# New order of calls on four engines, new PSUM banks and fewer waits in a fused decoder layer

## The diff under test

The order of the calls changes in the lists of all four engines, and with it the PSUM bank that most calls use, and the waits for a bank to come free. Waits of TensorE for loads and for prepared constants are made once, at the first call that needs them, not at every call. The products of the layer are the same; `keep_warm` goes from 32 products to 18 (11, 3, 4, 4, 8, 2 to 11, 2, 4, 1). Between the `...` lines, the lists are reordered in the same manner.

```diff
             build_picker()
             rstd(0, 0)
             heads_outside_dims(0, 0)
+            rstd(0, 1)
+            eps_group(1)
             heads_outside_dims(1, 1)
             cast_identity()
-            build_ident64()
-            eps_group(1)
-            eps_group(2)
-            rstd(0, 1)
             rstd(0, 2)
             rstd(0, 3)
+            build_ident64()
             mask(0, 0)
+            tap_diagonals(0)
             mask(0, 1)
-            tap_diagonals(0)
+            mask(1, 0)
             tap_diagonals(1)
+            mask(1, 1)
...
+            mask(3, 1)
+            rstd(1, 1)
             tap_diagonals(5)
+            rstd(1, 2)
+            rstd(1, 3)
+            rstd(2, 0)
             tap_diagonals(6)
+            rstd(2, 1)
+            rstd(2, 2)
             tap_diagonals(7)
-            mask(2, 0)
-            mask(2, 1)
-            split_bias()
-            rstd(1, 0)
-            rstd(1, 1)
-            mask(3, 0)
-            mask(3, 1)
-            rstd(1, 2)
-            rstd(2, 0)
-            rstd(2, 1)
-            rstd(1, 3)
-            rstd(2, 2)
             rstd(2, 3)
...
             heads_outside_dims(0, 1)
+            xn1T_copy(0, 4)
             heads_outside_dims(1, 0)
-            xn1T_copy(0, 4)
-            k_copy(0, 5)
-            xn1T_copy(1, 4)
-            xn1T_copy(2, 6)
+            xn1T_copy(1, 5)
+            k_copy(0, 6)
+            k_copy(1, 5)
             square(0, 0, 0)
             square(0, 0, 1)
-            k_copy(1, 6)
-            xn1T_copy(3, 5)
-            k_copy(2, 7)
+            xn1T_copy(2, 5)
             square(1, 1, 0)
             square(1, 1, 1)
-            k_copy(3, 5)
-            v_copy(0, 7)
-            v_copy(1, 6)
+            v_copy(0, 4)
+            k_copy(2, 7)
+            xn1T_copy(3, 5)
             square(1, 0, 0)
             square(1, 0, 1)
-            sum_weights(1)
+            v_copy(1, 6)
...
             build_pick()
-            build_head_mask()
             stats(0, 0)
-            build_eps()
             moments(0, 0)
+            norm(0, 0)
             stats(0, 1)
             moments(0, 1)
-            norm(0, 0)
+            norm(0, 1)
+            build_eps()
+            build_head_mask()
             stats(0, 2)
+            split_heads(0, 4)
             moments(0, 2)
+            norm(0, 2)
             stats(0, 3)
             moments(0, 3)
-            norm(0, 1)
-            split_heads(0, 4)
-            norm(0, 2)
+            split_heads(1, 6)
             norm(0, 3)
             sum_weights(0)
-            split_heads(1, 4)
-            weight_mean(0, 7)
+            split_heads(2, 7)
+            weight_mean(0, 5)
...
-            quantised_rows(1)
+            up_scaled(0, 1, 0)
+            floor_down()
             quantised_rows(2)
...
             round_hidden(0, 1)
+            token_undo(1)
             scale_hidden(1, 0)
             scale_hidden(1, 1)
             round_hidden(1, 0)
             round_hidden(1, 1)
-            hidden_max(2, 0, 5)
-            finish(0, 7)
-            hidden_max(2, 1, 4)
-            hidden_max(3, 0, 5)
-            hidden_max(3, 1, 7)
+            hidden_max(2, 0, 4)
+            hidden_max(2, 1, 5)
+            hidden_max(3, 0, 7)
             token_clip(2)
+            finish(0, 6)
+            token_inverse(2)
+            hidden_max(3, 1, 4)
+            token_undo(2)
             token_clip(3)
-            token_inverse(2)
+            scale_hidden(2, 0)
             token_inverse(3)
-            token_undo(1)
-            token_undo(2)
-            finish(1, 6)
-            scale_hidden(2, 0)
             scale_hidden(2, 1)
             round_hidden(2, 0)
+            scale_hidden(3, 0)
             round_hidden(2, 1)
-            scale_hidden(3, 0)
             scale_hidden(3, 1)
             round_hidden(3, 0)
+            token_undo(3)
             round_hidden(3, 1)
-            finish(2, 5)
-            token_undo(3)
-            finish(3, 6)
+            finish(1, 5)
+            finish(2, 6)
+            finish(3, 4)
...
 
             def project(s, t, bank, *after):
                 pe.wait_ge(xn1T_ready, t + 1)
-                pe.wait_ge((wq_ready, wk_ready)[s], KD)
+                if t == 0:
+                    pe.wait_ge((wq_ready, wk_ready)[s], KD)
                 free(*after)
                 for m in range(KD):
                     col = s * D + m * P
...
             def convolve(w, c, banks, *after):
 
                 a, e = WINDOW[w]
-                pe.wait_ge(diag_ready, CALLS[w][c][-1] + 1)
-                pe.wait_ge(cb_rows_ready, 1)
-                pe.wait_ge(picker_ready, 1)
+                if w == 0:
+                    pe.wait_ge(diag_ready, CALLS[w][c][-1] + 1)
+                if w == c == 0:
+                    pe.wait_ge(cb_rows_ready, 1)
+                    pe.wait_ge(picker_ready, 1)
                 pe.wait_ge(hs_ready, 2 * w + CALLS[w][c][-1] // 4 + 1)
                 free(*after)
...
             pe.wait_ge(consts_ready, 2)
             keep_warm(11, 0, ones)
             norm1_transpose(0, 4)
-            keep_warm(3, 1, ones)
-            project(0, 0, 4, (xn1T_ready, 1))
-            project(1, 0, 5)
-            keep_warm(4, 1, ones)
-            norm1_transpose(1, 4, (q_ready, 1))
-            norm1_transpose(2, 6)
+            keep_warm(2, 4, ones, (xn1T_ready, 1))
+            project(0, 0, 4)
+            norm1_transpose(1, 5)
+            project(1, 0, 6)
+            project(1, 1, 5)
             scores(0, 0)
-            project(1, 1, 6, (xn1T_ready, 3))
-            project(0, 1, 4, (xn1T_ready, 2))
-            norm1_transpose(3, 5, (k_ready, 1))
+            norm1_transpose(2, 5, (k_ready, 2))
+            project(0, 1, 6)
+            values_of(0, 4)
+            scores(1, 1, (squared, 2))
+            norm1_transpose(3, 5, (xn1T_ready, 3))
+            values_of(1, 6)
             project(1, 2, 7)
-            scores(1, 1, (squared, 2))
-            weights_total(0, 7, (k_ready, 3))
-            project(1, 3, 5, (xn1T_ready, 4))
-            values_of(0, 7, (mean_ready[0], 1))
-            values_of(1, 6, (k_ready, 2))
             scores(1, 0, (squared, 4))
-            sum_values(0, 0, 7, (v_ready, 1))
-            project(0, 2, 6, (v_ready, 2))
-            project(0, 3, 5, (k_ready, 4))
+            weights_total(0, 5, (xn1T_ready, 4))
+            project(0, 2, 7)
+            project(1, 3, 4)
             scores(2, 2, (squared, 6))
-            sum_values(1, 0, 5, (q_ready, 4))
+            sum_values(0, 0, 6, (v_ready, 2))
+            sum_values(1, 0, 5, (mean_ready[0], 1))
...
-            spread_hidden_scales(1, 6, (hs_ready, 8))
-            convolve(3, 1, (4, 2), (token_max_ready, 4), (silu_ready, 12))
-            hidden_rows(2, 0, 5, (silu_ready, 14))
-            ffn_down(0, 0, 7, (silu_ready, 14))
-            ffn_down(0, 1, 7)
-            hidden_rows(2, 1, 4, (silu_ready, 16))
-            hidden_rows(3, 0, 5, (token_max_ready, 5))
-            hidden_rows(3, 1, 7, (out_ready, 1))
-            ffn_down(1, 0, 6, (s2B_ready, 2))
-            ffn_down(1, 1, 6)
-            keep_warm(4, 0, ones)
-            spread_hidden_scales(2, 7, (token_max_ready, 8))
-            spread_hidden_scales(3, 5, (token_max_ready, 7))
-            keep_warm(8, 0, ones)
-            ffn_down(2, 0, 5, (s2B_ready, 4))
-            ffn_down(2, 1, 5)
-            keep_warm(2, 0, ones)
-            ffn_down(3, 0, 6, (out_ready, 2))
-            ffn_down(3, 1, 6)
...
+            context_up(3, 1, 4)
+            xqT_transpose(0, 7, (x2_ready, 3))
+            context_down(3, 0, 5)
+            xqT_transpose(1, 7, (xqT_ready, 1))
+            ffn_up(0, 0, 6)
+            ffn_up(0, 1, 0)
+            ffn_up(1, 0, 7)
+            context_down(3, 1, 5)
+            convolve(0, 0, (6, 4))
+            xqT_transpose(2, 5, (x2_ready, 4))
+            ffn_up(1, 1, 0)
+            convolve(0, 1, (1, 2))
+            convolve(1, 0, (6, 7), (silu_ready, 1))
+            convolve(1, 1, (4, 2), (silu_ready, 4))
+            ffn_up(2, 0, 5)
+            hidden_rows(0, 0, 7)
+            hidden_rows(0, 1, 4)
+            ffn_up(2, 1, 6)
+            convolve(2, 0, (5, 2))
+            xqT_transpose(3, 4)
+            spread_hidden_scales(0, 7)
+            convolve(2, 1, (6, 1))
+            ffn_up(3, 0, 4)
+            hidden_rows(1, 0, 5)
+            hidden_rows(1, 1, 6)
+            ffn_up(3, 1, 7)
+            convolve(3, 0, (4, 1))
+            spread_hidden_scales(1, 6)
+            convolve(3, 1, (7, 5))
+            hidden_rows(2, 0, 4)
+            ffn_down(0, 0, 6)
+            hidden_rows(2, 1, 5)
+            hidden_rows(3, 0, 7)
+            ffn_down(0, 1, 6)
+            hidden_rows(3, 1, 4, (token_max_ready, 5))
+            ffn_down(1, 0, 5, (token_max_ready, 6))
+            spread_hidden_scales(2, 6)
+            keep_warm(4, 6, ones, (s2B_ready, 3))
```

(244 more changed lines are left out.)

66 lines of the change are left out of this document (8 added, 58 removed).

## The program it belongs to

```python
x = x + attn(layernorm(x)) @ Wo
# attn, 16 heads of 16: A = ((q @ k.T) / 4) ** 2, causal mask; o = (A @ v) / (A.sum(-1) + 1e-5)
h = layernorm(x) @ ctx.T                       # ctx is 512 x 256
x = x + (gelu(h) * h) @ ctx
u = bit_linear(layernorm(x), w1)               # rows to 8 bits, weights to -1, 0, 1; 256 -> 1024
u = silu(depthwise_conv1d(u, conv_w, conv_b))  # three taps along the tokens
x = x + bit_linear(u, w2)                      # 1024 -> 256
```

## The kernel as it stood

| | before |
|---|---|
| median of 3 runs | 101.87 us (101.82 to 102.36) |
| profiled execution, its own time | 100.86 us |
| its span, slowest core (all: 98.1 to 99.0) | 99.0 us |
| TensorE products (PE) busy | 92.4 us, 93% |
| VectorE (DVE) busy | 58.4 us, 59% |
| ScalarE (ACT) busy | 49.4 us, 50% |
| GpSimd (POOL) busy | 28.1 us, 28% |
| granted TensorE clock, mean by core | 0.999 to 1.000 |
| chain that ended last | PE 73%, DMA 11%, DVE 8%, issue 3% |

### One profiled run, no edit

One profiled execution on the slowest core, in us unless ns is written; L12 is line 12 of the kernel. 1 busy time (PEld: TensorE's weight loads), 2 busy tenths in 40 slices (PEclk: granted clock), 3 DMA queues, 4 the chain that ended last, 5 costly groups with the idle time before them and its releaser, 6 DMA issues.

```text
span 99.0 us, 3275 instructions; the slowest of 8 cores (98.1 to 99.0 us)
## 1 busy us (share of the span) xinstructions
PE 92.4 (93%) x1373; PEld 78.7 (79%) x1373; DVE 58.4 (59%) x152; ACT 49.4 (50%) x93; POOL 28.1 (28%) x61
## 2 busy tenths in 40 slices
PE   5967997999999999999999999999999999999970
PEld 5957986869878678797779889889899887899850
DVE  1333738595304073041497478984496959799981
ACT  2323375659987855788974633026956160320100
POOL 6648426089996022700250001220020000000000
PEclk9999999999999999999999999999999999999999
DMA  0899997910000000000000000000000000001102
GB/s 11 219 177 275 355 315 205 306 65 0 7 0 0 0 7 3 0 7 3 0 7 0 0 0 7 0 7 0 0 7 0 7 0 0 7 0 53 60 3 106
DMA packets 4799, 5.49 MB, mean 55 GB/s; under 512 B 688, under 2 KB 4272, under 8 KB 4784
## 3 DMA queue, kind: packets, MB, share of 16 engines
q1 hardware_dynamic: 4240, 4.75, 15.6%
q10 hardware_dynamic: 544, 0.52, 2.5%
HBM read 4.75 MB, written 0.52 MB: 53 GB/s over the span
## 4 chain that ended last, share of the span: by engine, by line
PE 73%; DMA 11%; DVE 8%; issue 3%; SPq 2%
PE psum L924 22%; DMA act_out<-w_up 11%; PE psum L1093 11%; PE psum L973 10%; PE psum L992 10%; PE psum L1037 7%; PE psum L1102 3%; DVE act_out L751 3%; PE psum L929 2%; PE psum L1001 2%; PE psum L1084 2%; PE psum L1117 2%; DVE mx L730 2%; DVE xn L764 1%; SPq L227 1%
## 5 line engine op out<-in xcount | busy, mean ns | idle before, releaser
L395 ACT ACTIVATE A<-psum 128x1024 f32<-128x1024 f32 x20 | 19.4, 1021 | 8.3 <-PE psum L973 8.3
L258 POOL TENSOR_TENSOR rs<-mv,neg_half 128x1 f32<-128x1 f32 x12 | 7.6, 634 | 33.8 <-DVE mv L593 33.7
L973 PE MATMUL psum<-qT,kT 32*128 32x256 f32 x160 | 11.5, 400 | 0.7 <-DVE qT L613 0.7
L1093 PE MATMUL psum<-hs,diags 64*64 64x128 f32 (+2 forms) x384 | 12.0, 269 | 0.0
L935 PE MATMUL psum<-ones 128*128 128x128 f32 x64 | 10.6, 328 | 1.2 <-POOL ones L320 1.2
L935 PEld LDWEIGHTS psum<-ones 128*128 128x128 f32 x64 | 9.9, 240 | 1.2 <-POOL ones L320 1.2
L1093 PEld LDWEIGHTS psum<-hs,diags 64*64 64x64 f32 x384 | 10.5, 133 | 0.0
L992 PE MATMUL psum<-A,V 128*32 128x128 f32 x320 | 10.2, 275 | 0.0
L269 POOL TENSOR_SCALAR_AFFINE_SELECT A<-A 128x1024 f32<-128x1024 f32 x8 | 8.6, 1099 | 5.4 <-ACT A L395 5.4
L992 PEld LDWEIGHTS psum<-A,V 128*32 128x32 f32 x320 | 8.3, 110 | 2.1 <-issue 2.0
L973 PEld LDWEIGHTS psum<-qT,kT 32*128 32x128 f32 x160 | 7.2, 184 | 2.9 <-issue 1.7
(11 more groups left out here) (110 smaller groups left out, 148.4 us busy)
## 6 DMA issues: line engine op xcount, KB each, us to landing
act_out<-w_up SPq DMA_DIRECT2D x1, 1024.0 KB, 11.3
act_out<-w_down SPq DMA_DIRECT2D x1, 1024.0 KB, 10.1
wqk_raw<-w_qk ACTq DMA_DIRECT2D x2, 256.0 KB, 5.7
ctxT<-ctx_cols SPq DMA_DIRECT2D x1, 512.0 KB, 9.9
ctxR<-ctx_rows SPq DMA_DIRECT2D x1, 512.0 KB, 12.2
out<-xn SPq DMA_DIRECT2D x4, 128.0 KB, 1.7
x_in<-x SPq DMA_DIRECT2D x2, 128.0 KB, 4.0
x_in<-x SPq DMA_DIRECT2D x1, 256.0 KB, 7.4
```

Of the source, the lines that this page charges most:

```text
L258: pool.tensor_tensor(rs[n][:, t:t + 1], mv[n][:, t, 1:2], neg_half[:, t:t + 1], ALU.pow).then_inc(rstd_ready[n], 1)
L395: act.activation(A[:, c % RING, 2 * h:2 * h + 2, :, :, :].rearrange("p r m e n -> p (r m e n)"), psum[:, 2 * h:2 * h + 2, :].rearrange("p ...
L973: ins = pe.matmul(psum[:, r, m * 2 * P:(m + 1) * 2 * P], kT[row:row + ROWS, j, m, :], qT[row:row + ROWS, t, m, :, :].rearrange("p e t -> p ...
L1093: ins = pe.matmul(bank_view(bank, w, c, b)[col:col + Q, n, :], diags[row:row + Q, f, tap, :], hs[row:row + Q, f, a + tap:e + tap], start=F ...
```

## Expected

TensorE was taken to bound the kernel, busy 69.61 of 69.82 us in the middle. The terms were written as 101.87 - 3.2 + 0.7 - 0.3 = 98.7 us, range 97.6 to 100.8.

## Timing with the edit

Faster: a run takes 5.1% less time than it did.

The changed kernel took 97.36 us, median of 4 runs (96.65 to 99.33), against 102.12 us (101.82 to 103.25) for the kernel before, timed beside it. The ratio of the two is 0.949, 95% interval 0.938 to 0.961. In the execution of 99.33 us one core ran part of the time at a lower clock; it is in the median and not in the ratio.

A forecast was written before the change was run, and what follows sets the result against it.

The forecast's parts named there:

- The start: Before the second scores call: that call near 13.6 against 16.97 us, 3.2 us ahead.
- the middle: Second scores call to last convolution: reordering TensorE's products can win almost nothing; 0.7 us longer.
- The tail: Behind the last convolution, 9.68 of 12.11 us VectorE's: moving the finish calls saves 0.3 us.
- an earlier first projection: In the head: first norm and first transposed copy come sooner, projection near 7.5 against 8.75, 1.2 us earlier.
- the 0.9 for four warm products: In the stretch after the first projection: four warm products are gone, 0.9 us.
- the 0.70 of waiting: In the head: TensorE's 0.70 us wait for tile 1's query copy goes, as the copy now precedes the weight sum.
- New waits: In the middle: feed-forward packed later, VectorE has the same work in a shorter stretch; 0.7 us charged.
- the limit in the feed-forward stage: Rival: convolutions wait for VectorE's scaled rows, 4 us of new waits, 102.6 us; slower overall had chance 0.09.

## Review

### Why the forecast had the sign right and the time too high

The kernel got 4.8 us faster (102.12 to 97.36 beside each other, ratio 0.949, 0.938 to 0.961); the mean span of the eight cores is 4.52 us shorter. The start gave half of that: the second of the ten scores calls begins 2.27 us earlier, at 14.03 on the mean of the cores where it was 16.30. Its main cause is that VectorE splits the second tile's queries ahead of its 2.3 us sum of the up weights, not behind it, so that the call no longer waits for the load of these weights. With this split alone put back, the call started at 16.20 on cores at full clock and the kernel took 100.22 us. The second cause is the middle, from that call to the last convolution: 1.81 us shorter on the mean, 2.02 (69.54 to 67.52) on cores that met no new wait. The tail gave 0.45.

**The step that failed: the middle.** It was forecast 0.7 us longer, on the ground that TensorE was busy 69.61 of 69.82 us there, so that "reordering products there can win almost nothing". It became 1.8 us shorter. Busy time in the profile is the union of pipelined products of some 275 ns each that start as little as 4 ns apart, so gaps of 50 to 200 ns between calls don't show in it: on core 2 of the changed kernel the share is just as full, 67.73 of 67.76. The starts of the products show them. What the runs told of the 2.02 us:

- Waits that TensorE makes once: 0.38 us. Made once in the old order, they took the stretch from 69.54 to 69.16; in the new order, with as many wait instructions as before (102 against 104), it took 67.90 against 67.52. About 0.3 of each 0.38 stands ahead of one or two convolutions, where waits long met stood behind one for VectorE's rows and cost about 0.11 us each; elsewhere they cost next to nothing.
- Order and banks: the remaining 1.64. Scores (32 rows of the array), value sums (32 weight columns) and convolutions (64 rows) fill part of the array. In the trace of before, the first fp32 product behind such a call is often long: 320 ns to the next start where 216 is usual for 128x256 products, 213 where 112 is usual for 128x128 ones. Before, the stretch changed 17 times from such calls into full-width ones, after, 13 times; the ten value sums stood in seven runs and stand in three. With two full-width calls put into runs of sums in the changed kernel, each pair of switches cost 0.33 and 0.31 us in the place where it stood. Four pairs fewer are 1.3 us by that, an estimate. Added up interval by interval, each against the usual one of its kind and against the new order with as many waits, the value sums are 0.5 us shorter, the full-width products next to partly filled calls 0.8, the convolutions 0.3 and changes between full-width calls 0.3; about 0.25 us more of work stands against it. In the last 0.3 are two waits for VectorE in the old order that the profile doesn't show as idle, 0.31 us together on every core. That the switch itself has this price was tested for the value sums alone; the reordering of the rest of the middle, and the banks, were not put back one by one.
- The Trainium skill ("TensorE: Matmul & The Clock Gate", Part 3, The mechanism) says that a weight load is pulled ahead of products in flight when it goes to other rows of the array or to the background weight buffer. Between full-width products here it is hidden: 112 ns from start to start with a load of 192 ns for each. The long first interval behind partly filled calls fits a weight load that isn't hidden, 0.10 us in 320 - 216, but no run here changed that alone.

**The sum was also added wrongly.** 101.87 - 3.2 + 0.7 - 0.3 is 99.1, not 98.7. By its own terms the forecast was 1.7 us too high, and the two misses partly cancelled: the middle 2.5 us too long, the start 0.9 too early. With the measured parts, 101.87 - 2.27 - 1.81 - 0.45 is 97.3.

**The start was over-sized.** 3.2 us were forecast, 2.27 came. Of it 1.2 was put on an earlier first projection, worked out from core 1, the slowest, where that projection stood at 8.75. The eight cores had it at 7.47 to 8.75, mean 8.12, since their loads land at different times; the new order brought 7.75, so 0.38. The copy of the first transposed tile did start 0.84 us earlier on the mean (7.60 to 6.76), but two warm products now stand between it and the projection, which starts 0.60 us behind the copy's end where it was 0.14. The 1.2, the 0.9 for four warm products and the 0.70 of waiting come to 2.8; the rest of the 3.2 had no row behind it.

The wait of 0.70 for the query split was rightly named, and hides more than its size. In the kernel before, the second scores call started 2.94 us behind the beginning of the weight sum on seven of eight cores, and the sum began when its load had landed, at 12.85 to 14.03. On the eighth, TensorE itself was later, 7.45 us behind its first projection. In the changed kernel the call stands 6.29 us behind the first projection on all eight. Worked out from these, an estimate: without the sum in its way the old order would have had the call at 8.12 + 7.45 = 15.57, 0.73 earlier; the shorter list of TensorE (four warm products and 0.2 us of work fewer) gives 1.17, the projection 0.38, together 2.28. As long as the call waits for the sum, the last two give nothing, so putting the split back costs all of 2.2. No run moved the split alone in the old order or put the four warm products back.

**New waits** were charged 0.7. One came on two of the eight cores, of another kind than named: GpSimd waits for the convolution weights between two attention masks, to 20.26 us on core 1, and TensorE loses 0.73 us there for the late mask (0.43 on core 7). With the masks ahead, no core waited for one. VectorE did not become the limit in the feed-forward stage: behind the start of the convolutions no wait of TensorE for it of 0.15 us or more shows ahead of the last one, though single convolutions start within 0.1 us of the rows that VectorE scales for them.

**The tail** was forecast 0.3 shorter and was 0.45 shorter; VectorE's busy time in it fell from 9.68 to 9.19 us on core 1, which fits, but no run tested it. Nine of its fourteen warm products are gone, and TensorE's mean clock there was 0.98: no cost that can be seen.

**What the start also protects** is the clock. With the first norm held back and the first copy behind a weight load, TensorE idled 1.90 us on one core and ran at a mean of 0.58 of its clock from 10 to 14 us; from its first projection to the second scores call it took 7.92 us where others took 6.29. 20 of 36 cores had a mean clock below 0.986 with that change, 15 of 32 with the query split put back, against 2 of 32 of the changed kernel and 16 of 174 of the one before.

### What to carry to other kernels

A TensorE that is busy all the time may still lose time between calls: compare starts, not busy shares, and count how often the order changes between products that fill part of the array and full-width ones (0.3 us for a pair here), before saying that reordering can win nothing. Look at what waits stand in a row behind one that is not met yet. Keep short, ready calls as fillers behind what another engine must finish first; two fillers moved away cost 1.7 us of waits. Where a call waits for a load, work out for each core when it could start without the load and when it can start with it: the later one counts, and gains on the other side give nothing until the load is out of the way. Take the gain at a start from all cores, not from the slowest.

### What the hardware did that was not expected

- A wait that is already met costs TensorE little on the mean and 0.11 us at the wrong place: 32 more cost 0.09 us in the new order, 16 cost 0.38 in the old, and of these 0.26 stood in a row of three behind a wait for VectorE. The instruction is real: the Trainium skill ("Perfetto Trace Analysis", Identifying Dependency Chains) says that further conditions may stand in separate event instructions ahead of the one that waits, and the traces show them, 123 before and 55 after.
- The length of one idle time doesn't tell whether the lower clock follows. It followed 1.90 us of idle time that ended at 8.95 us (first norm held back, core 0) and 1.16 us that ended at 6.64 (masks moved, core 6), but not 2.05 us that ended at 15.99 (query split put back, core 0), 1.74 us that ended at 8.92 (waits made once, core 6), or 1.40 us that ended at 6.87 in the kernel before (core 4).
- The middle stretch repeats to 0.02 us over cores and executions, but for whole steps: on some cores a pause of 0.27 us stands inside a run of value sums, with nothing in the trace that ends it. The first projection differs by over 1 us between cores of one execution with the landing of the loads.
